# Ternary feed-forward as one pipeline, loads issued one stage ahead, one preparation pass in the last stage

## The diff under test

The loads of a stage are issued by SP during the stage before (`fetch_next`), on tiles that are placed at the other side of SBUF, and a stage waits for them where it uses them (`landed`). The first layer's expert weights, the second layer's self-attention (`l1_attn`), and two of the three matrices of `l1_ffn` are still loaded in their own stage. The program's first phase waits for the first group of x and two tables alone. `l1_ffn` becomes one phase, unrolled over its groups: TensorE turns and multiplies the hidden rows of one group behind the gate and up products of the next, and both rounding passes of a row stay on VectorE, while ScalarE sums the magnitudes of two of the weight matrices and makes all the copies of turned tiles. `l3_ffn` prepares both matrices, adds the low-rank products and normalises its first group in one phase.

```diff
+def fetch_next(k, sp):
+    for dst, src in k.coming:
+        sp.dma_start(dst, src).then_inc(k.loaded[1 - k.mine], 16)
+    k.issued[1 - k.mine] += len(k.coming)
+    k.coming = []
+def landed(k, engine):
+    if k.due:
+        engine.wait_ge(k.loaded[k.mine], 16 * k.due)
+def land_part(k, late=()):
+    part = Part("land", "late")
+    @part.sync
+    def _(sp, s):
+        for dst, src in late:
+            sp.dma_start(dst, src).then_inc(s["late"], 16)
+        if late:
+            sp.wait_ge(s["late"], 16 * len(late))
+        fetch_next(k, sp)
+        landed(k, sp)
+        yield
+    return part
...
+        size, row_ = sb(k, stack, "size", [P, 3, 2]), sb(k, stack, "row", [1, 2, 2])
+        quantise = Part("quantise", "step peaked turned maxed spread made took")
+        both = (wf, wp)
+        LORA = [(0, kt, c) for kt in range(KD) for c in range(INNER // 512)] + [(1, m, 0) for m in range(M)]
+        BANKS = (1, 2, 3, 6, 7)
+        def lora_bank(n):
+            which, _, _ = LORA[n]
+            return k.ps[:, BANKS[n % len(BANKS)], 0:(512, DIM)[which]]
+        @quantise.vector
+        def _(dve, s):
+            link = Link(dve, s["step"])
+            v = nc.vector
+            for which, w in enumerate(both):
+                v.tensor_reduce(size[:, 0, which:which + 1], w[:, :, :], AX.XY, ALU.max, apply_absolute_value=True).then_inc(s["peaked"], 1)
+            yield
+            dve.wait_ge(s["turned"], 1)
+            link(v.tensor_reduce(row_[:, 0, :], k.ps[0:1, 0, 0:2 * P].rearrange("p (w c) -> p w c", w=2), AX.X, ALU.max))
+            v.tensor_scalar(row_[:, 1, :], row_[:, 0, :], 1.0 / 127.0, None, ALU.mult).then_inc(s["maxed"], 1)
+            yield
+            dve.wait_ge(s["spread"], 1)
+            link(v.tensor_copy(size[:, 1, :], k.ps[:, 0, 0:2]))
+            link(v.reciprocal(size[:, 2, :], size[:, 1, :]))
+            for which, w in enumerate(both):
+                link(v.tensor_scalar(w[:, :, :], w[:, :, :], size[:, 2, which:which + 1], MAGIC, ALU.mult, ALU.add))
+                link(v.tensor_scalar(w[:, :, :], w[:, :, :], MAGIC, 127.0, ALU.subtract, ALU.min))
+                link(v.tensor_scalar(w[:, :, :], w[:, :, :], -128.0, size[:, 1, which:which + 1], ALU.max, ALU.mult))
+                yield
+            for n, (which, m, c) in enumerate(LORA):
+                dst = wp[:, m, :] if which else wf[:, m, sl(c, 512)]
+                dve.wait_ge(s["made"], n + 1)
+                v.scalar_tensor_tensor(dst, lora_bank(n), 2.0, dst, ALU.mult, ALU.add).then_inc(s["took"], 1)
+            yield
+        @quantise.tensor
+        def _(pe, s):
+            for which in range(2):
+                pe.wait_ge(s["peaked"], which + 1)
+                last = nc.tensor.transpose(k.ps[0:1, 0, sl(which)], size[:, 0, which:which + 1], k.ident[:, :])
+            last.then_inc(s["turned"], 1)
+            yield
+            pe.wait_ge(s["maxed"], 1)
+            nc.tensor.matmul(k.ps[:, 0, 0:2], k.ones[0:1, 0:P], row_[:, 1, :], start=True, stop=True).then_inc(s["spread"], 1)
+            yield
+            yield
+            yield
+            for n, (which, m, c) in enumerate(LORA):
+                if n >= len(BANKS):
+                    pe.wait_ge(s["took"], n + 1 - len(BANKS))
+                left, right = (ap[:, sl(m)], bpT[:, :]) if which else (af[:, sl(m)], bfT[:, sl(c, 512)])
+                nc.tensor.matmul(lora_bank(n), left, right, start=True, stop=True).then_inc(s["made"], 1)
+            yield
+        side_by_side(k, (quantise, 1), (norm_part(k, 0, lambda kt: k.xT[:, kt, :], (4, 5)), 1))
...
+        def jobs_of(slot):
+            if slot < 0:
+                return [("x", 0)]
+            jobs = [("x", slot + 1)] if slot + 1 < GROUPS else []
+            if slot == 0:
+                jobs.append(("spread",))
+            if slot >= 1:
+                jobs += [("hidden", slot - 1, i) for i in range(M // 2)] + [("down", slot - 1, i) for i in range(GROUP // 2)]
+            return jobs
+        JOBS = [job for slot in range(-1, GROUPS + 1) for job in jobs_of(slot)]
+        TAKER = {"x": "act", "hidden": "act", "spread": "dve", "down": "dve"}
...
+                for i, ready in enumerate((s["summed"], s["summed_up"])):
+                    pe.wait_ge(ready, 1)
+                    nc.tensor.matmul(k.ps[:, 7 - 2 * i, 0:1], k.ones[:, :], size[:, i, 0:1], start=True, stop=True).then_inc(s["spread"], 1)
+                for job in jobs_of(-1):
+                    make(job)
+                for slot in range(GROUPS + 1):
+                    if slot < GROUPS:
+                        for m in range(UNITS):
+                            unit(slot, m)
+                    for job in jobs_of(slot):
+                        make(job)
...
+                root(0)
+                add_up(1, s["late_up"], s["summed_up"])
+                for job in jobs_of(-1):
+                    take(job)
+                for slot in range(GROUPS + 1):
+                    if slot < GROUPS:
+                        for m in range(UNITS):
+                            u = UNITS * slot + m
+                            act.wait_ge(s["gated"], u + 1)
+                            if u >= DEEP:
+                                act.wait_ge(s["multiplied"], u + 1 - DEEP)
+                            nc.scalar.activation(gate[:, u % DEEP, :], gate_bank(u), ACT.Silu,
+                                                 scale=factor[slot % 2][:, 0, m // HALVES:m // HALVES + 1]).then_inc(s["silued"], 1)
+                    if slot == 0:
+                        act.wait_ge(s["summed_up"], 1)
+                        add_up(2, s["late_down"], s["summed_down"])
+                    if slot + 1 < GROUPS:
+                        root(slot + 1)
+                    for job in jobs_of(slot):
+                        if TAKER[job[0]] == "act":
+                            take(job)
...
+                def norm(g):
+                    dve.wait_ge(s["rooted"], g + 1)
+                    for j in range(GROUP):
+                        last = v.tensor_scalar(k.normed[:, j, :], row(g, j), k.moments[:, j, 0:1], k.rstd[:, j:j + 1], ALU.subtract, ALU.mult)
+                    link(last)
+                    inverses(k.normed[:, :, :])
+                    for j in range(GROUP):
+                        last = v.tensor_scalar(k.normed[:, j, :], k.normed[:, j, :], inverse[:, j:j + 1], MAGIC, ALU.mult, ALU.add)
+                    link(last)
+                    if g:
+                        job_made(dve, ("x", g - 1))
+                    for i in range(2):
+                        if g == 0 and i == 1:
+                            dve.wait_ge(s["spread"], 2)
+                            make_ternary(1, k.ps[:, 5, 0:1])
+                        link(v.tensor_scalar(factor[g % 2][:, i, :], peak[:, :], 1.0 / 127.0, size[:, i, 1:2], ALU.mult, ALU.mult))
+                        if i == 0:
+                            v.tensor_scalar(rounded_x[:, :, :], k.normed[:, :, :], MAGIC, 127.0, ALU.subtract, ALU.min).then_inc(s["rounded_x"], 1)
+                def multiply(g, m):
+                    u = UNITS * g + m
+                    j = m // HALVES
+                    dve.wait_ge(s["upped"], u + 1)
+                    dve.wait_ge(s["silued"], u + 1)
+                    return v.scalar_tensor_tensor(rows[g % 2][:, j, sl(m % HALVES, CHUNK)], up_bank(u), factor[g % 2][:, 1, j:j + 1],
+                                                  gate[:, u % DEEP, :], ALU.mult, ALU.mult).then_inc(s["multiplied"], 1)
+                def scale(g):
+                    here = rows[g % 2]
+                    dve.wait_ge(s["multiplied"], UNITS * (g + 1))
+                    inverses(here[:, :, :])
+                    for j in range(GROUP):
+                        last = v.tensor_scalar(here[:, j, :], here[:, j, :], inverse[:, j:j + 1], MAGIC, ALU.mult, ALU.add).then_inc(s["scaled"], 1)
+                    dve.wait_ge(s["scaled"], GROUP * (g + 1))
+                    if g >= 2:
+                        job_made(dve, ("hidden", g - 2, M // 2 - 1))
+                    v.tensor_scalar(rounded[g % 2][:, :, :], here[:, :, :], MAGIC, 127.0, ALU.subtract, ALU.min).then_inc(s["rounded"], 1)
+                def down_scale(g):
+                    link(v.tensor_scalar(down_factor[g % 2][:, :], peak[:, :], 1.0 / 127.0, size[:, 2, 1:2], ALU.mult, ALU.mult))
+                def add(job):
+                    _, g, i = job
+                    job_made(dve, job)
+                    for j in range(2):
+                        t = 2 * i + j
+                        last = v.scalar_tensor_tensor(row(g, t), bank(job)[:, sl(j, DIM)], down_factor[g % 2][:, t:t + 1], row(g, t), ALU.mult, ALU.add)
+                    last.then_inc(s["dve_took"], 1)
+                v.tensor_copy(identb[:, :], k.ident[:, :])
+                landed(k, dve)
```

(199 more changed lines are left out.)

215 lines of the change are left out of this document (59 added, 156 removed).

## The program it belongs to

```python
# second layer's feed-forward: 8-bit activations, ternary weights
def _weight_quant(w):
    scale = 1.0 / jnp.clip(jnp.mean(jnp.abs(w)), 1e-05)
    return jnp.clip(jnp.round(w * scale), -1.0, 1.0) / scale
def _act_quant(x):
    scale = 127.0 / jnp.clip(jnp.max(jnp.abs(x), axis=-1, keepdims=True), 1e-05)
    return jnp.clip(jnp.round(x * scale), -128.0, 127.0) / scale
def _bitlinear(x, w):
    return jnp.einsum('bsi,oi->bso', _act_quant(x), _weight_quant(w))
# x = x + bitlinear(silu(bitlinear(n, w_gate)) * bitlinear(n, w_up), w_down), n = layernorm(x)
...
# last layer's feed-forward: two weight matrices rounded to 8 bits by their largest value,
# each with a low-rank product added to it, then gelu between them
```

## Where the time went without the edit

| | us |
|---|---|
| median of 3 runs | 4012.87 (4006.11 to 4015.5) |
| the profiled execution | 4004.93 |
| its span | 4003.1 |
| PE busy | 3269.9 (82%) |
| PE weight loads busy | 1904.0 (48%) |
| DVE busy | 2220.4 (55%) |
| ACT busy | 1769.2 (44%) |
| POOL busy | 969.5 (24%) |

### Profiler output for the unedited kernel

One profiled execution on the slowest core, in us unless ns is written; L12 is line 12 of the kernel. 1 busy time (PEld: TensorE's weight loads), 2 busy tenths in 40 slices (PEclk: granted clock), 3 DMA queues, 4 the chain that ended last, 5 costly groups with the idle time before them and its releaser, 6 DMA issues. The chain is left out here.

```text
span 4003.1 us, 55287 instructions
## 1 busy us (share of the span) xinstructions
PE 3269.9 (82%) x18700; PEld 1904.0 (48%) x18720; DVE 2220.4 (55%) x4540; ACT 1769.2 (44%) x4133; POOL 969.5 (24%) x1163
## 2 busy tenths in 40 slices
PE   5968659999697998445899897385999999998768
PEld 3645438887464565323455645362233333324535
DVE  5755454456554455574555354335888888855431
ACT  5936613333141443222545343012677777774311
POOL 2524545425410122000444321103111111112100
PEclk9978759999797999667988899597899999999979
DMA  9100056657201000001000000213000000000000
GB/s 306 45 18 1 5 198 218 207 170 213 66 2 44 1 1 1 32 0 50 1 1 1 10 14 12 106 59 103 16 17 17 17 17 17 17 8 16 11 12 21
DMA packets 153904, 206.93 MB, mean 52 GB/s; under 512 B 21715, under 2 KB 134996, under 8 KB 151796
## 3 DMA queue, kind: packets, MB, share of 16 engines
q1 hardware_dynamic: 139812, 165.71, 12.9%
q0 software_dynamic: 13824, 37.77, 2.9%
HBM read 115.19 MB, written 88.21 MB: 51 GB/s over the span
## 5 line engine op out<-in xcount | busy, mean ns | idle before, releaser
L3658 DVE TENSOR_REDUCE peaks<-ps 128x1 f32<-128x1024 f32 x512 | 609.0, 1221 | 147.9 <-PE ps L3604 142.8
L3686 ACT ACTIVATE attn<-ps 128x512 f32<-128x512 f32 x1024 | 535.4, 601 | 118.1 <-PE ps L3595 116.4
L3604 PE MATMUL ps<-keys,queries 96*128 96x512 bf16 x1024 | 396.4, 393 | 18.4 <-DMA keys<-parts 14.4
L3595 PE MATMUL ps<-queries,keys 99*128 99x512 bf16 x1024 | 390.1, 384 | 3.5 <-ACT attn L3686 2.7
L3617 PE MATMUL ps<-attn,head_values 128*32 128x512 f32 x2048 | 272.3, 604 | 0.0
L1040 POOL TENSOR_TENSOR attn_w<-attn_w,attn_share 128x512 f32<-128x512 f32 x128 | 133.2, 1046 | 513.8 <-DVE attn_share L928 513.8
L3595 PEld LDWEIGHTS ps<-queries,keys 99*128 99x128 bf16 x1024 | 99.0, 97 | 306.6 <-ACT attn L3686 222.1
L1729 PE MATMUL ps<-experts,tileT 128*128 x884 | 228.0, 380 | 0.0
L1913 DVE COPY normed<-ps 128x256 f32<-128x256 f32 x221 | 93.8, 424 | 184.0 <-PE ps L1745 183.2
L973 ACT ACTIVATE attn_w<-attn_w 128x512 f32<-128x512 f32 x128 | 80.3, 627 | 210.5 <-DVE attn_w L922 210.5
L1638 POOL DMA_INDIRECT routed_rows<-rows,index x128 | 127.3, 994 | 149.4 <-DVE normed L1913 109.9
(11 more groups left out here) (621 smaller groups left out, 7173.8 us busy)
## 6 DMA issues: line engine op xcount, KB each, us to landing
tile_in<-routed_rows SPq DMA_DIRECT2D x244, 128.0 KB, 2.3
expert_rows<-normed SPq DMA_DIRECT2D x221, 128.0 KB, 2.0
routed_rows<-zeros SPq DMA_DIRECT2D x2, 8064.0 KB, 45.6
experts<-in_L_ffn_experts SPq DMA_DIRECT2D x4, 3072.0 KB, 21.3
routed_rows<-zeros SPq DMA_DIRECT2D x1, 12160.0 KB, 62.3
experts<-in_L_ffn_experts SPq DMA_DIRECT2D x8, 1024.0 KB, 13.3
parts<-parts SPq DMA_DIRECT2D x48, 128.0 KB, 1.8
queries<-parts SPq DMA_DIRECT2D x96, 64.0 KB, 2.2
```

What stands on the lines that cost most here:

```text
L3595: nc.tensor.matmul(bank(("score", n)), keys[h % 3][0:DEEP, sl(kt)], queries[h % 3][0:DEEP, sl(c, CHUNK)], start=True, stop=True).then_inc( ...
L3604: last = nc.tensor.matmul(k.ps[:, SB + p % PB, :], queries[h % 3][0:ROWS, sl(t)], keys[h % 3][0:ROWS, sl(c, CHUNK)], start=True, stop=True)
L3658: v.tensor_reduce(peaks[:, r % 2, i // 2, i % 2:i % 2 + 1], k.ps[:, at:at + 2, :], AX.XY, ALU.max).then_inc(s["maxed"], 1)
L3686: nc.scalar.activation(attn[:, n % RING, :], bank(("score", n)), ACT.Exp, scale=1.0 / 16.0).then_inc(s["read"], 1)
```

## Expected

The prediction took waits and VectorE work to lie on the path where TensorE is not the limit, since phases follow one another. Gains 45 + 22 + 11 + 13 + 6 + 11 - 6 = 102 us gave 3911 us, range 3880 to 3950.

## Timing with the edit

Change in run time: -2.5%.

The changed kernel takes 3906.93 us (median of 4 runs, 3904.32 to 3910.62), the kernel before 4009.49 us in the same comparison. The ratio is 0.975, 95% interval 0.9722 to 0.9779. The kernel before varied more from execution to execution (3994.92 to 4015.5 us) than the changed one.

The account below looks back on a forecast made before the run.

Parts of the forecast that it names:

- The ternary stage: Ternary feed-forward (`l1_ffn`): 190.8 us falls to about 145 us, paced by one ordered VectorE stream; a gain of 45 us.
- the allowance of 28 us: Ternary feed-forward: 28 us beyond VectorE's 117 us, for table loads, the start, and the last group's products with nothing hiding them.
- The last stage's preparation: Last stage (`l3_ffn`): early loads and one pass cut preparation from 48.5 to about 27 us; a gain of 22 us.
- the second cross-attention: Second layer's cross-attention: its load wait of 11.3 us is gained whole, counted as 11 us.
- the third self-attention: Third layer's self-attention: of about 18 us load wait, some 5 go back to issuing the next loads; gain 13 us.
- The start: Start of the program: a gain of about 6 us.
- The other cross-attentions and routing stages: Cross-attentions other than the second layer's, and the routing stages: a gain of about 11 us together.
- The loss in the second self-attention: Second layer's self-attention: its own loads stay late and the next loads are issued behind them; 6 us lost.
- The way to end slower: Whole kernel: TensorE's mean clock grant 4% below 0.883 adds about 130 us, giving about 4040 us; chance of slower 0.03.

## Looking back

### Why the prediction was right

The forecast was 3911 us and the measured time 3906.93. The main cause of the gain is that waits which lay on the path were filled, and the largest share is the rewritten ternary stage: with its old form put back alone, the kernel took 3957.52 us and the stage 187.1 us instead of 136.0, which is 51 of the 98 us. Two more shares were measured by undoing one part. Early loads were worth 34.3 us, good to some 8 us and net of what issuing them cost: with every stage loading its own weights the kernel took 3961.9 us, and seven stages together 34.3 us more. The single preparation pass of the last stage was worth 10.6 us: with the old preparation put back alone, that stage took 168.1 us instead of 157.5.

The ternary stage, a gain of 45 us by the forecast: measured 54.1 (190.1 to 136.0 us). The mechanism held: a stage paced by one in-order VectorE stream plus an allowance. The work was forecast at 117 us and is 113.9; the allowance of 28 us is 22.1. The forecast was too careful on both. VectorE's three longest waits in this stage before (waiting instruction, releaser: total, times, longest) were for turned tiles, for ScalarE's silu and for the loads:

```profile
DVE roundedT L231 <- PE ps L222: 19.1, 19, 2.2
DVE rows L2797 <- ACT gate L2789: 12.5, 9, 2.4
DVE identb L2702 <- PEq L58: 11.2, 1, 11.2
```

The forecast named the first and the third; the second, which it did not name, fell to 1.8 us as well. That overlap between groups matters was shown by turning it off alone: the kernel took 3930.28 us, the stage 163.9, and VectorE's wait for the down products rose from 8.8 to 35.6 us. It is half of the stage's gain. The other half is, by the rows and not by a run for each, the wait for loads and VectorE work that is no longer there: two sums over weight matrices (4.5 us) and copies (8.5 us), which ScalarE took without becoming the limit (busy for 56 of 136 us).

The last stage's preparation, 48.5 to 27 us by the forecast: it takes 25.8 us. The stage shrank by 21.2 us against 22.

Loads: the second cross-attention gained 10.1 us against 11, the third self-attention 15.1 against 13. In the latter the forecast had seen that issuing the next stage's loads holds up the phase; the wait fell from 18.8 to 7.1 us.

The start was mis-sized, 6 us by the forecast and 2.4 measured. The first phase did end 5.7 us earlier (VectorE starts at 11.8 instead of 17.5 us). But the second now ends only when all early loads of the stage have landed, the cross-attention's context among them, for which SP waited 2.8 us there; its end came 4.2 us earlier (23.8 against 28.0). The rest of the stage took 1.8 us longer, with TensorE busy 1.7 us longer.

The other cross-attentions and routing stages together were put at 11 us and gave 5.6. The fourth cross-attention gave 7.0; the routing stages, whose loads had mostly been hidden, gave 1.0 and nothing. The third cross-attention lost 2.4. Its opening gained 2.0 us: the main work began 8.9 us after the stage's start, against 10.9 before. The rest ran 4.4 us longer. These are its stretches before, in the changed kernel, and in the changed kernel with the old ternary stage put back (stretch, length, busy time of TensorE, of its weight loads, of VectorE, ScalarE and GpSimd, with counts, then granted clock, share and rate of transfers):

```profile
2308.40:2494.90 186.50, 167.63 (x984) 100.71 (x984) 96.81 (x202) 73.49 (x126) 42.73 (x36) 0.95 0.00 1
2235.20:2426.10 190.90, 172.07 (x984) 101.70 (x984) 96.77 (x202) 73.47 (x126) 42.69 (x36) 0.93 0.09 38
2290.90:2476.80 185.90, 167.11 (x984) 100.49 (x984) 96.61 (x202) 73.43 (x126) 42.46 (x36) 0.96 0.09 39
```

The same 984 matmuls kept TensorE busy 4.4 us longer in the second row, at a lower granted clock. The third row issues and moves the same early loads in this stage and is as short as the first, so the loads are not what costs here. The forecast had no term for a grant that differs within one stage; why it differs is open.

The loss in the second self-attention was put at 6 us and was 10.6. With the issue of the next loads moved out of the phase that all engines wait for, 7.3 us came back in its opening (its first work came 8.9 us after the stage's start instead of 16.2). Of the remaining 3.3 us, 2.4 are TensorE's, which was busy 175.7 us there after 173.3 before, for the same matmuls; the cause is open.

The way to end slower, a lower TensorE clock, did not happen over the whole: the mean grant was 0.891 after 0.883, and TensorE's busy time rose by 7.8 us of 3270.

The terms sum to 102 us by the forecast and to 98.4 us between the two profiled executions. That the total came so near is partly luck. The ternary stage gave 9 us more than forecast and the third self-attention 2, which made up for most of the misses at the start (4 us), in the other cross-attentions (5) and in the second self-attention (5). And the executions of the kernel before lie between 3994.92 and 4015.5 us, so an agreement closer than some 10 us says nothing.

### What to carry to other kernels

Where one engine works for two thirds of a stage and waits for the rest, put the next group's products of the other engines behind its rounding; here that was 28 us of a 190 us stage, and merging phases, loading the first matrix early and moving sums and copies to an idle engine together brought about as much again. Loading one stage ahead returns what the stage waited, but the issuing of those loads is work too: here nine issues took SP 6.8 us, between 0.4 and 2.2 us each, inside a phase that every engine waits for, and cost 7 us, so issue them in a phase where the issuing engine is not the last. And when loads move early, look at what their waits were: with one count over small tables and 8 MB of weights, a stage took 16.8 us longer as soon as its loads were not early.

### What the runs showed of the hardware

The first stage runs at two speeds with the same instructions. Stretches of the first stage of the changed kernel, and of the changed kernel with the old preparation of the last stage put back, whose first stage is the same (columns as in the stretches above):

```profile
0.00:211.80 211.80, 161.10 (x1248) 102.16 (x1248) 135.03 (x288) 151.51 (x617) 86.45 (x72) 0.98 0.53 174
```
```profile
0.00:218.60 218.60, 169.02 (x1248) 106.70 (x1248) 134.22 (x288) 151.25 (x617) 86.72 (x72) 0.93 0.52 168
```

The work of VectorE, ScalarE and GpSimd agrees within a microsecond, TensorE's is 7.9 us longer, and the granted clock is 0.93 instead of 0.98: more of the stretch ran at the lower of the two levels, 1.2 GHz. The kernels with the old ternary stage put back (219.9 us, 0.94) and with every stage loading its own weights (218.1 us, 0.94) show the same. The third cross-attention, which differed by 5 us at 0.93 and 0.96, is a second case. Why the grant differs was not tried. Effects under 10 us are therefore better read from the stage that the edit touches than from the whole time, and there beside TensorE's busy time for the same instructions.

A switch of ScalarE's function table shows here as one load of 1.28 us and nothing more. Timeline of ScalarE in the changed kernel, at the end of a slot of the ternary stage:

```profile
1729.80 0.69 ACT L2892 ACTIVATE gate<-ps,factor 128x512 f32<-128x512 f32 x1 [1.76 <-PE ps L2843]
1730.50 1.28 ACT L2864 ACT_TABLE_LOAD   x1
1731.80 0.20 ACT L2864 ACTIVATE rstd<-rstd 128x4 f32<-128x4 f32 x1
```

The square root begins 0.02 us behind the load, and the load 0.01 us behind the silu. The Trainium skill, "ScalarE: Activation LUTs", section "What ACT_TABLE_LOAD costs", gives about 1283 ns for the load, with which the trace agrees, and about 1380 ns of drain in addition; no such gap is in these rows, and the measurement decides.
